# Routing tokens to experts: slot lists from one-hot products instead of scattered stores, and batches taken in a pipeline

## The chip, the cores and the metric

One Trainium2 chip, one of its cores. The metric is the device time of one execution in microseconds (us); three runs of the kernel before gave 6927.42, 6929.27 and 6939.19 us, with a median of 6929.27 us. The engines are named as the profile names them: PE (TensorE matmuls), PEld (its weight loads), DVE (VectorE), ACT (ScalarE), POOL (GpSimd) and SP (the engine that issues most DMAs).

## The reference, cut to what matters

The input `x` is (8, 512, 64, 64) in f32. A layer norm over channels, a fixed up-and-down filter pair with a leaky ReLU between, and a residual give a new `x`; its 8 x 64 x 64 = 32768 pixels are tokens of 512 channels. Each token is normed again and sent to experts:

```
scores = sigmoid(x2 @ gate_w.T)                       # 64 experts in 8 groups of 8
s = scores + gate_b
group_scores = top_k(s per group, 2).sum(-1)          # the best 4 groups are kept
idx = top_k(s, the other groups masked out, 8)        # 8 experts per token
w = scores[idx] / sum(scores[idx]) * 2.5
pos = running count of earlier picks of the same expert, in token order
xb[expert, pos] = token   if pos < 1024, else dropped
h = silu(xb @ w1) * (xb @ w3);  yb = h @ w2           # per expert, 1024 slots
out = token + sum over its 8 picks of yb[expert, pos] * w    (dropped picks give 0)
```

An expert takes the first 1024 tokens that pick it. So once all 64 experts are full, later tokens need no routing at all.

## The kernel before, in words

`metaformer` runs four phases one after the other, each with its own buffers and a barrier between: `conv_phase` (norm, filters, residual; it also fills two scratch tensors with zeros), `route_phase`, `expert_phase` and `finish_phase`.

`route_phase` takes the tokens in batches of 512 (TOK, four tiles of 128 tokens), 64 batches in all and 8 to an image. Its scratch results are `tokens` (each token's row), `normed_rows` (the normed row as an f16 pair, and 64 weights) and `slot_tokens`, a list of 64 x 1024 entries that says which token sits in each slot of each expert; it is first filled with harmless indices past the last token (L924).

One batch goes like this. SP loads 512 pixels x 512 channels (`r_xs`, L929). PE turns them to token rows and multiplies them with the gate weights (`turn`, L995: 16 transposes and 16 f32 products). ACT copies the rows out of PSUM (L972). DVE takes mean and variance (L796, L799), ACT the square root (L974), DVE the normed rows (L807), ACT their f16 part (L977), DVE the remainder (L816), DVE the logits (L812), ACT the sigmoid (L980). DVE then adds the bias, finds each group's two best by one 8-wide sort for each of 32 groups (L823), masks groups, finds the 8 best experts (L846, L849) and the weights (L861). PE counts picks by products with a triangular matrix (L1016, L1019; semaphore `s_p`), DVE turns the counts into slot numbers (L865 to L879), and counts which of the 8 ranks still has a pick that is kept (L889 to L896). For each such rank POOL sends four indirect DMAs (L960), each of which stores 128 token numbers of 4 bytes at 128 slots.

The order is written by hand. Every engine runs through the batches in turn (`batches`, L748), and DVE's list of 104 steps is one chain: the next batch's statistics come after the last step of this one. PE turns batch b+1 only once DVE has the logits of b (L1011). Slot numbers have two buffers: before DVE writes them again (L905) it waits for the scatters of two batches ago.

Each batch also sets a flag (L886) that says whether the batch after next is needed. From the third batch on, an engine reads the flag and jumps over the batch when it is 0; the loop `over_pairs` (L646) holds two batches and jumps back after them. In this execution 28 batches run.

`expert_phase` starts by loading the slot lists (L1131), gathers the rows of an expert's slots, runs the products and scatter-adds the results into `tokens`. `finish_phase` loads the 28 batches of tokens back, turns them to channels on PE and stores them, with the same `batches` and `over_pairs`, and two buffers.

Of the kernel before, what the change touches and what calls it, by code (L numbers as in the profile page):

```python
# [12 lines left out]
P = 128  # L13
# [599 lines left out]
TOK = TB * P  # L613
GROUPS, PICK_GROUPS, TOPK = 8, 4, 8
# [5 lines left out]
LN_T_EPS = 1e-5  # L620

class Steps:
# [5 lines left out]
    def begin(self, index, per):  # L628
        self.base, self.j, self.per = index * per, 0, per
# [6 lines left out]
    def sync(self, settle=False):  # L636


        self.eng.wait_ge(self.sem, self.base + self.j)
        if settle:  # L640
            self.eng.sem_inc(self.passed, 1)

    def end(self):
        assert self.j == self.per, (self.j, self.per)

def over_pairs(eng, flags, images, per_image, pair):  # L646


    with eng.Fori(1, per_image // 2) as i:
        pair(i)  # L650
    with eng.Fori(1, images) as n:  # L651
        go = eng.value_load(flags[0:1, bass.ds(n * per_image, 1)], min_val=0, max_val=1)  # L652
        with eng.If(go):  # L653
            with eng.Fori(0, per_image // 2) as j:  # L654
                pair(n * (per_image // 2) + j)

def route_phase(nc, out, gate_wt, gate_b, consts, xtok, xrows, slots, flags, executed):
# [16 lines left out]
    out_v = out.rearrange("n (k p) h w -> n p k (h w)", p=P)  # L674
    with ExitStack() as ctx:
# [25 lines left out]
        mk, mk16 = sb("mk", [P, TB, E]), sb("mk16", [P, TB, E], F16)  # L701
# [3 lines left out]
        idx = sb("idx", [P, 2, TB, 8], U32)  # L705
        wsel, wsum, winv = sb("wsel", [P, TB, E]), sb("wsum", [P, TB]), sb("winv", [P, TB])
        tid, tid_u = sb("tid", [P, TB]), sb("tid_u", [P, 2, TB], U32)
        gap, gmin = sb("gap", [P, E]), sb("gmin", [P, 1])
        consts_f = sb("consts", [P, consts.shape[1]])
        first_slot, first_tok = consts_f[:, 3 * P:3 * P + E], consts_f[:, 3 * P + E:3 * P + E + TB]  # L710
        empty_f = consts_f[:, 3 * P + E + TB:]
        init_ids = sb("init_ids", [P, E * CAP // P], U32)
# [4 lines left out]
        c_ps = ps("c_ps", [P, 512])  # L717

        s_in, s_prep, s_init, s_gs = sem("inputs"), sem("prepared"), sem("initialised"), sem("gate_sums")
        s_ii, s_dd = sem("cleared"), sem("dve_steps")  # L720
        s_ld = [sem("loaded0"), sem("loaded1")]
        s_t, s_p = sem("turned"), sem("counted")
        s_xt, s_sd, s_xh, s_sg = sem("xt_copied"), sem("std"), sem("x_hi"), sem("scores")
        s_flag, s_pass = sem("flag_set"), sem("pass")
        s_kept = sem("kept_counted")
        kept = sb("kept", [P, TB, TOPK], F16)
        kept_n = sb("kept_n", [1, TOPK])
        some = sb("some_kept", [1, 2, TOPK], I32)
        some_f = sb("some_kept_f", [1, TOPK])
        ranks = sb("ranks", [1, 1])  # L730
        issued_f = sb("issued_f", [1, 2])
        issued = sb("issued", [1, 2], I32)
        s_ranks = sem("ranks_read")
        s_stx, s_str = [sem("xt_stored0"), sem("xt_stored1")], [sem("rows_stored0"), sem("rows_stored1")]
        s_sc = [sem("ids_scattered0"), sem("ids_scattered1")]
        DSTEPS = 104
# [11 lines left out]
        def batches(eng, body):  # L748

            eng.wait_ge(s_prep, 7)
            for b in range(2):
                body(b, b)
                wait(eng, s_flag, b)

            def pair(i):
                for s in range(2):
                    b = i * 2 + s
                    go = eng.value_load(flags[0:1, bass.ds(b, 1)], min_val=0, max_val=1)  # L760
                    with eng.If(go):
                        body(b, s)

                        eng.wait_ge(s_flag, b)
                        eng.sem_inc(s_pass, 1)

            over_pairs(eng, flags, NI, BPI, pair)

        @block.vector
        def _(dve):  # L770
            dve.memset(flags[:], 0).then_inc(s_ii, 1)
            dve.memset(executed[:], 0).then_inc(s_ii, 1)
            dve.memset(g12[:], -BIG).then_inc(s_prep, 1)
            dve.memset(issued_f[:], 0.0).then_inc(s_prep, 1)
            dve.memset(r8[:], -BIG).then_inc(s_prep, 1)
            dve.wait_ge(s_in, 48)
            dve.tensor_copy(tri16[:].rearrange("p a q -> p (a q)"), consts_f[:, 0:2 * P]).then_inc(s_gs, 1)

            dve.tensor_copy(init_ids[:], empty_f).then_inc(s_ii, 1)
            dve.tensor_copy(tid[:], first_tok).then_inc(s_prep, 1)  # L780
# [4 lines left out]
            dve.wait_ge(s_ii, 3)  # L785
            dve.wait_ge(s_gs, 3)
            dve.memset(flags[0:1, 0:2], 1).then_inc(s_prep, 1)

            def body(b, s):
                d = Steps(dve, s_dd)  # L790
                d.passed = s_pass
                d.begin(b, DSTEPS)
                dve.wait_ge(s_ii, b + 3)
                dve.wait_ge(s_xt, b + 1)
                for i in range(TB):
                    d.did(dve.bn_stats(st6[:, i], xt[:, s, i]))  # L796
                d.sync(settle=True)
                for i in range(TB):
                    d.did(dve.bn_aggr(mv[:, i], st6[:, i]))  # L799
                d.sync()  # L800
                at["ve"] = d.did(dve.tensor_scalar(ve[:], mv[:, :, 1], LN_T_EPS, None, ALU.add))
                dve.wait_ge(s_sd, b + 1)
                d.did(dve.reciprocal(rstd[:], sd[:]))
                d.sync()
                wait(dve, s_xh, b)
                for i in range(TB):
                    at["xn"] = d.did(dve.tensor_scalar(xn[:, i], xt[:, s, i], mv[:, i, 0:1], rstd[:, i:i + 1],  # L807
                                                       ALU.subtract, ALU.mult))
                d.did(dve.tensor_scalar(nrstd[:], rstd[:], -1.0, None, ALU.mult))

                for i in range(TB):
                    at["lg"] = d.did(dve.scalar_tensor_tensor(  # L812
                        out=lg[:, i], in0=gsum[:], scalar=mv[:, i, 0:1], in1=g_ps[:, i * E:(i + 1) * E],
                        op0=ALU.mult, op1=ALU.subtract))
                dve.wait_ge(s_xh, b + 1)
                d.did(dve.tensor_tensor(lo_part(s), xn[:], hi_part(s), ALU.subtract))  # L816
                dve.wait_ge(s_sg, b + 1)
                d.did(dve.tensor_tensor(sg[:], sc[:], gb[:].unsqueeze(1).broadcast_to([P, TB, E]), ALU.add))
                d.sync(settle=True)

                for i in range(TB):
                    for g in range(GROUPS):
                        d.did(dve.max(srt[:, i, g], sg[:, i, g * EG:(g + 1) * EG]))  # L823
                d.sync()
                d.did(dve.tensor_tensor(g12[:, :, 0:GROUPS], srt[:, :, :, 0], srt[:, :, :, 1], ALU.add))
                d.sync(settle=True)
                for i in range(TB):
                    d.did(dve.max(v8g[:, i], g12[:, i, 0:GROUPS]))
                d.sync()
                d.did(dve.tensor_copy(r8[:, :, 0:PICK_GROUPS], v8g[:, :, 0:PICK_GROUPS]))  # L830
                d.sync(settle=True)
                for i in range(TB):
                    d.did(dve.match_replace(mr[:, i], r8[:, i], g12[:, i], BIG))
# [11 lines left out]
                for i in range(TB):  # L845
                    d.did(dve.max(v8e[:, i], sm[:, i]))  # L846
# [655 lines left out]
```

## Time and profile before

| | us |
|---|---|
| median of three runs | 6929.27 |
| the profiled execution, first to last instruction (its span) | 7205.7 |
| routing: first DMA of `route_phase` to the load of the slot lists | 1377 |
| busy in the routing: DVE / PE / ACT / POOL | 602 / 305 / 212 / 710 |

The profile is of one execution, and its span is 276 us longer than the median of the runs; the page has no time for that execution beside the span. Durations below are of this execution. A line such as `L960` is a line of the kernel; `x676` is the number of instructions. In a timeline the columns are start in us, duration in us, engine, line, operation, output <- inputs, count, and in brackets how long the engine had been idle and who ended the wait (`issue`: nothing that the profile shows; `remote`: a semaphore whose sender isn't told). PEclk is the granted TensorE clock as a share of 2.4 GHz.

### The profile page before, as it was taken

How to read it: one execution, taken by the hardware profiler on the slowest of the kernel's cores; microseconds unless marked ns; L12 is line 12 of the kernel's file. 1: busy time of each engine (PE TensorE's matmuls, PEld its weight loads, DVE VectorE, ACT ScalarE, POOL GpSimd, SP SyncE). 2: the span in 40 equal slices, each digit the busy share in tenths (PEclk: the TensorE clock that was granted, in tenths of full speed). 3: DMA queues.
4: the chain of work that ended last, by engine and by line, in shares of the span. 5: the costliest groups of instructions: out<-in, count | busy, mean ns of one | idle time of the engine just before them, and what ended most of it. 6: DMA issues, size and time to landing. Idle time of an engine off the chain costs nothing. (4 is left out here: it accounts for less than half of the span.)

```text
span 7205.7 us, 197350 instructions
## 1 busy us (share of the span) xinstructions
PE 5290.9 (73%) x62188; PEld 3696.1 (51%) x62189; DVE 4809.2 (67%) x10522; ACT 3731.1 (52%) x7395; POOL 5025.0 (70%) x4936
## 2 busy tenths in 40 slices
PE   3788888888888888886211122259999999999984
PEld 3666666666666666675211122235555555555544
DVE  8999999999999999886333444634544555445531
ACT  5777777777777777785111111224444444444431
POOL 5778988889989988885565665236666666666641
PEclk9999999999999999998555555579999999999996
DMA  5223223233323323222522212358888888788868
GB/s 122 79 78 85 84 84 85 85 87 90 85 83 85 85 83 85 65 72 88 55 55 62 67 55 74 110 127 176 174 170 172 172 177 177 170 172 172 176 128 315
DMA packets 872328, 822.32 MB, mean 114 GB/s; under 512 B 592019, under 2 KB 658451, under 8 KB 872213
## 3 DMA queue, kind: packets, MB, share of 16 engines
q1 hardware_dynamic: 726656, 505.49, 24.7%
q0 software_dynamic: 143936, 315.03, 21.8%
q14 instruction: 90, 0.73, 0.0%
q10 hardware_dynamic: 1620, 0.64, 0.0%
q8 instruction: 26, 0.43, 0.0%
HBM read 380.23 MB, written 440.75 MB: 114 GB/s over the span
## 5 line engine op out<-in xcount | busy, mean ns | idle before, releaser
L271 POOL TENSOR_TENSOR z_lo<-z_leaky,z_hi 128x1242 f16<-128x1242 f32 x512 | 1321.3, 2581 | 244.6 <-ACT z_hi L339 244.6
L1183 POOL DMA_INDIRECT tokens<-e_y,e_scatter_ids x512 | 797.9, 1558 | 631.2 <-ACT e_y L1229 514.1
L960 POOL DMA_INDIRECT slot_tokens<-r_tid_u,r_idx x676 | 709.8, 1050 | 631.2 <-issue 472.7
L314 ACT ACTIVATE z_relu<-z_ps 128x414 f32<-128x414 f32 x1536 | 788.3, 514 | 425.9 <-PE z_ps L471 410.0
L471 PE MATMUL z_ps<-c_up_cols_hi,v_hi 128*128 128x138 f16 (+1 forms) x5120 | 994.0, 237 | 0.0
L427 DVE SCALAR_TENSOR_TENSOR z_leaky<-z_ps,z_relu 128x414 f32<-128x414 f32 x1536 | 860.3, 580 | 197.3 <-ACT z_relu L314 181.8
L471 PE MATMUL z_ps<-c_up_cols_lo,v_hi 128*128 128x138 f16 (+1 forms) x5120 | 980.6, 232 | 0.0
L471 PE MATMUL z_ps<-c_up_cols_hi,v_lo 128*128 128x138 f16 (+1 forms) x5120 | 979.1, 232 | 0.0
L1296 PE MATMUL e_h_ps<-e_xt_hi,e_w_hi 128*128 128x512 f16 x2048 | 777.1, 379 | 1.0 <-DVE e_xt_lo L1249 1.0
L1296 PE MATMUL e_h_ps<-e_xt_lo,e_w_hi 128*128 128x512 f16 x2048 | 777.0, 379 | 0.0
L1296 PE MATMUL e_h_ps<-e_xt_hi,e_w_lo 128*128 128x512 f16 x2048 | 777.0, 379 | 0.0
L471 PE MATMUL w_ps<-c_down_main_hi,z_hi 128*128 128x64 f16 x4096 | 416.0, 194 | 456.2 <-POOL zc_lo L277 387.1
L1162 POOL DMA_INDIRECT e_rows<-normed_rows,e_gather_ids x512 | 575.1, 1123 | 201.5 <-issue 136.5
L339 ACT ACTIVATE z_hi<-z_leaky 128x1242 f16<-128x1242 f32 x512 | 632.5, 1235 | 129.1 <-DVE z_leaky L431 127.2
L471 PEld LDWEIGHTS w_ps<-c_down_main_hi,z_hi 128*128 128x128 f16 x4096 | 362.3, 98 | 602.0 <-POOL zc_lo L277 355.3
L494 PE MATMUL z_ps<-bias_row,c_bias_ones_hi 128*128 (+1 forms) x1536 | 526.6, 343 | 136.6 <-DVE v_lo L435 133.5
L1207 ACT ACTIVATE e_xt_hi<-e_x_ps 128x512 f16<-128x512 f32 x512 | 304.4, 595 | 584.6 <-PE e_x_ps L1296 571.6
L255 POOL TENSOR_TENSOR xn<-x_ring,stats 128x256 f32 (+1 forms) x512 | 470.6, 919 | 112.7 <-issue 57.5
L471 PEld LDWEIGHTS z_ps<-c_up_cols_lo,v_hi 128*128 128x128 f16 (+1 forms) x5120 | 486.5, 105 | 106.8 <-issue 24.4
L471 PEld LDWEIGHTS z_ps<-c_up_cols_hi,v_hi 128*128 128x128 f16 (+1 forms) x5120 | 483.2, 104 | 58.3 <-issue 1.9
L261 POOL TENSOR_TENSOR xn<-xn,stats 128x256 f32<-128x256 f32 x512 | 410.6, 802 | 109.5 <-POOL xn L255 108.7
L471 PEld LDWEIGHTS z_ps<-c_up_cols_hi,v_lo 128*128 128x128 f16 (+1 forms) x5120 | 486.0, 105 | 0.0
(225 smaller groups left out, 17327.1 us busy)
## 6 DMA issues: line engine op xcount, KB each, us to landing
e_w_f<-w_dram SPq DMA_DIRECT2D x192, 512.0 KB
normed_rows<-zeros SPq DMA_DIRECT2D x132, 576.0 KB, 4.9
tokens<-zeros SPq DMA_DIRECT2D x132, 512.0 KB, 4.8
x_ring<-x_dram SPq DMA_DIRECT2D x128, 512.0 KB, 4.1
out_dram<-out_sb SPq DMA_DIRECT2D x512, 128.0 KB, 2.0
normed_rows<-r_rows SPq DMA_DIRECT2D x28, 1152.0 KB
r_xs<-out_dram SPq DMA_DIRECT2D x29, 1024.0 KB
tokens<-r_xt SPq DMA_DIRECT2D x28, 1024.0 KB
```

Source lines behind the costliest of these rows:

```text
L255: pool.tensor_tensor(xn[:, s], ring[:, slot(g), :], st[:, :, 0:1, :].rearrange("p a b w -> p (a b) w").broadcast_to([P, JG, W]), ALU.subtr ...
L261: pool.tensor_tensor(xn[:, s], xn[:, s], st[:, :, 1:2, :].rearrange("p a b w -> p (a b) w").broadcast_to([P, JG, W]), ALU.mult).then_inc(s ...
L271: pool.tensor_tensor(ZD[1][:, s].rearrange("p a b -> p (a b)"), zk[:, s], ZD[0][:, s].rearrange("p a b -> p (a b)"), ALU.subtract).then_in ...
L314: act.activation(zr[:, c], z_ps[:, c, 0:3 * UP], ACT.Relu, scale=0.2).then_inc(s_zr, 1)
L339: act.activation(ZD[0][:, s].rearrange("p a b -> p (a b)"), zk[:, s], ACT.Copy).then_inc(s_zh, 1)
L427: dve.scalar_tensor_tensor(out=zk[:, s, c * 3 * UP:(c + 1) * 3 * UP], in0=z_ps[:, c, 0:3 * UP], scalar=-CLAMP, in1=zr[:, c], op0=ALU.max, ...
L471: return pe.matmul(dst, a, b, start=first, stop=False, skip_group_check=True)
L494: pe.matmul(z_ps[:, c, 0:nmain * UP], ones_rows, bias_row[:, bass.ds((g % G) * CG + 3 * c, nmain)].unsqueeze(2).broadcast_to([P, nmain, UP ...
L960: pool.indirect_dma_start(slots, bass.IndirectOffsetOnAxis(ap=idx[:, s, i, k:k + 1], axis=0), tid_u[:, s, i:i + 1], None, bounds_check=E * ...
L1162: pool.indirect_dma_start(rows[:, s, t], None, xrows, bass.IndirectOffsetOnAxis(ap=gather_ids[:, s, t:t + 1], axis=0)).then_inc(s_g[s], 16)
L1183: pool.indirect_dma_start(xtok, bass.IndirectOffsetOnAxis(ap=scatter_ids[:, s, t:t + 1], axis=0), yb[:, s, t], None, compute_op=ALU.add).t ...
L1296: return pe.matmul(dst, a, b, start=first, stop=last, skip_group_check=True)
```

## The change

- **Slot lists.** `slot_tokens` is no longer scattered to. A slot number is split into its high byte (0 to 255) and low byte. For a tile of 128 tokens and one rank, POOL writes `is_hi` (token, 256): the token's number + 1 where the column equals the high byte, else 0. DVE or ACT writes `past_lo` (token, 257): a step that changes value at the low byte (0 and 2 by DVE's compare, -1 and 1 by ACT's `Sign`). Their product on PE, summed over all tokens and ranks of four batches in PSUM (two banks, `l_ps`), gives a table whose neighbour differences are 2 x (token + 1) in the right slot. DVE takes the table once per four batches (`list_taken`) and adds it to `listed`; after the last batch it is stored to `slot_tokens` by one DMA. ACT does ranks 0 to 4 (`ACT_RANKS`), DVE ranks 5 to 7. The count of kept picks, the scatters and their bookkeeping go.
- **Pipeline.** Each engine's iteration b now mixes work of several batches: PE turns b+2, makes the lists of b-1, counts b, gates b+2; ACT scores b+1, makes `past_lo` of b, norms b+1, copies b+2 out of PSUM; DVE picks experts for b with the statistics of b+1 and the `past_lo` of b-1 in between; POOL makes `is_hi` of b and the f16 remainder of b+1. SP loads three batches ahead.
- **Small steps.** The two best of a group come from 11 `tensor_tensor` max/min passes over all groups (a tournament) instead of 32 sorts. The normed rows move from DVE to ACT (`Identity` with scale and bias), the f16 remainder from DVE to POOL; one of two masks goes.
- **Blocks.** Four batches (`QB`) form a block: flags are set and read once per block, by its third batch, and the loop body holds four batches, in `route_phase` and in `finish_phase`.

```diff
+QB = 4
+RADIX = 256
+HALVES = 2
+EDGES = RADIX + 1
+ACT_RANKS = 5
-def over_pairs(eng, flags, images, per_image, pair):
-    with eng.Fori(1, per_image // 2) as i:
-        pair(i)
+def over_blocks(eng, flags, images, per_image, block):
+    block(0)
+    def gated(i):
+        go = eng.value_load(flags[0:1, bass.ds(i, 1)], min_val=0, max_val=1)
+        with eng.If(go):
+            block(i)
+    with eng.Fori(1, per_image) as i:
+        gated(i)
...
+        def past_lo_dve(eng, b, s, i, k):
...
+            eng.tensor_scalar(past_lo[:, i, k, 0:EDGES], edges16[:, 0:EDGES], lo_f[:, s, i, k:k + 1], 2.0,
+                              ALU.is_ge, ALU.mult).then_inc(s_bd, 1)
...
         @block.vector
...
+            def list_taken(i):
+                dve.wait_ge(s_oh, i * (QB * TB))
+                dve.tensor_copy(l_sb[:], l_ps[:, :, 0:EDGES]).then_inc(s_ev, 1)
+                dve.tensor_tensor(found[:], l_sb[:, :, 1:EDGES], l_sb[:, :, 0:RADIX], ALU.subtract).then_inc(s_ev, 1)
...
-                    for g in range(GROUPS):
-                        d.did(dve.max(srt[:, i, g], sg[:, i, g * EG:(g + 1) * EG]))
+                j = d.did(dve.tensor_tensor(top4[:], by_group[:, :, 0:4], by_group[:, :, 4:8], ALU.max))
+                k = d.did(dve.tensor_tensor(sec4[:], by_group[:, :, 0:4], by_group[:, :, 4:8], ALU.min))
...
+                stat(b + 1, o, 0)
...
+                dve.wait_ge(s_p, b + 1)
+                j = d.did(dve.tensor_tensor(pos[:], p_ps[:, 0:TB * E].rearrange("p (i e) -> p i e", i=TB),
...
+                j = d.did(dve.tensor_scalar(at_i[:], t8[:], -1.0, None, ALU.add))
+                j = d.did(dve.tensor_scalar(hi_i[:], at_i[:], 8, None, ALU.logical_shift_right))
+                k = d.did(dve.tensor_scalar(lo_i[:], at_i[:], RADIX - 1, None, ALU.bitwise_and))
...
+                at["edge"] = d.did(dve.tensor_scalar(edge[:, s], lo_f[:, s], -1.0, 0.5, ALU.mult, ALU.add))
+                at["lg"] = logits(b + 1, 3)
+                if q == 0 and not first:
+                    list_taken(blk)
...
         @block.gpsimd
-                for k in range(TOPK):
-                    some_k = pool.value_load(some[0:1, s, k:k + 1], min_val=0, max_val=1)
-                    with pool.If(some_k):
-                        for i in range(TB):
-                            pool.indirect_dma_start(slots, bass.IndirectOffsetOnAxis(ap=idx[:, s, i, k:k + 1], axis=0),
+            def iteration(b, blk, q, s):
+                pool.wait_ge(s_dd, step(b, "hi"))
+                for i in range(TB):
+                    wait(pool, s_oh, (b - 1) * TB + i + 1)
+                    for k in range(TOPK):
+                        m = pool.tensor_scalar(is_hi[:, i, k], edges16[:, 1:EDGES], hi_f[:, s, i, k:k + 1],
+                                               tokens[:, q, i:i + 1], ALU.is_equal, ALU.mult)
+                    m.then_inc(s_hi, 1)
+                x_lo(b + 1, 1 - s)
...
         @block.scalar
+            def iteration(b, blk, q, s):
+                deviation(b + 1)
+                scored(b + 1)
+                act.wait_ge(s_dd, step(b, "edge"))
+                for i in range(TB):
+                    wait(act, s_oh, (b - 1) * TB + i + 1)
+                    for k in range(ACT_RANKS):
+                        m = act.activation(past_lo[:, i, k, 0:EDGES], edges16[:, 0:EDGES], ACT.Sign,
+                                           bias=edge[:, s, i, k:k + 1])
+                    m.then_inc(s_ba, 1)
+                normed(b + 1, 1 - s)
+                copied(b + 2, s)
...
+        def list_tile(pe, b, blk, q, i):
+            pe.wait_ge(s_hi, b * TB + i + 1)
+            pe.wait_ge(s_ba, b * TB + i + 1)
+            pe.wait_ge(s_bd, b * BD + (i + 1) * (TOPK - ACT_RANKS))
+            for k in range(TOPK):
+                for h in range(HALVES):
+                    m = pe.matmul(l_ps[:, h, 0:EDGES], is_hi[:, i, k, h * P:(h + 1) * P], past_lo[:, i, k, 0:EDGES],
+                                  start=q == 0 and i == 0 and k == 0, stop=False, skip_group_check=True)
+            m.then_inc(s_oh, 1)
...
         @block.tensor
+            def iteration(b, blk, q, s):
+                turn(b + 2, s)
+                if not isinstance(b, int) or b:
+                    for i in range(TB):
+                        list_tile(pe, b - 1, blk, (q - 1) % QB, i)
+                pe.wait_ge(s_dd, step(b, "mk"))
                 for i in range(TB):
                     for j in range(i + 1):
                         pe.matmul(p_ps[:, i * E:(i + 1) * E], tri16[:, 0 if j == i else 1], mk16[:, j],
...
+                gate(b + 2, s)
```

`turn(b)` waits for `s_xt >= b`: ACT must have copied batch b-1 out of the one PSUM buffer `t_ps`. After the last batch a second block on DVE, PE and SP makes the lists of that batch, adds the fill for empty slots and stores the list.

## Rows read from the trace of the kernel before

**Rows 1.** The page's head, and where the chain of waits begins.
```profile
span 7205.7 us, 197350 instructions
...
7017.55 0.06 issue
```
**Rows 2.** Stages: length, busy us (instructions) of PE, PEld, DVE, ACT, POOL; PEclk; DMA.
```profile
100.00:3300.00 3200.00, 2619.75 (x45716) 2149.67 (x45714) 2943.40 (x5481) 2481.57 (x5477) 2780.77 (x2954) 0.96 0.29 82
3361.00:4738.00 1377.00, 305.41 (x1820) 292.92 (x1820) 602.28 (x3203) 212.20 (x251) 709.77 (x676) 0.52 0.28 69
4800.00:6950.00 2150.00, 2145.75 (x12870) 1092.69 (x12869) 1073.81 (x1485) 899.78 (x1423) 1380.64 (x1107) 1.00 0.81 172
7017.00:7205.00 188.00, 86.05 (x448) 77.53 (x448) 34.27 (x28) 28.66 (x28) 21.20 (x28) 0.69 0.85 313
```
**Rows 3.** Timeline, one batch with all 32 scatters, on DVE and POOL.
```profile
3803.72 2.47 DVE L796 BATCH_NORM_STATS2 r_st<-r_xt 128x6 f32<-128x512 f32 x4 [2.23 <-issue]
...
3836.20 0.74 DVE L861 TENSOR_SCALAR r_rows<-r_wsel,r_winv 128x64 f32<-128x64 f32 x4 [1.22 <-DVE r_winv L858]
...
3848.93 0.42 DVE L865 TENSOR_TENSOR r_pos<-r_p_ps,r_base 128x256 f32<-128x256 f32 x1 [11.99 <-remote]
...
3851.27 0.60 DVE L879 MAX8 r_t<-r_slot 128x8 f32<-128x64 f32 x4
...
3856.90 2.47 DVE L796 BATCH_NORM_STATS2 r_st<-r_xt 128x6 f32<-128x512 f32 x4 [0.95 <-issue]
3857.01 0.97 POOL L960 DMA_INDIRECT slot_tokens<-r_tid_u,r_idx  x1 [11.55 <-issue]
3858.29 0.97 POOL L960 DMA_INDIRECT slot_tokens<-r_tid_u,r_idx  x1 [0.30 <-issue]
```
**Rows 4.** Timeline, three late batches with four or eight scatters, on DVE.
```profile
4620.06 0.38 DVE L799 BATCH_NORM_AGGREGATE r_mv<-r_st 128x2 f32<-128x6 f32 x4
...
4655.26 0.38 DVE L799 BATCH_NORM_AGGREGATE r_mv<-r_st 128x2 f32<-128x6 f32 x4
...
4684.24 0.38 DVE L799 BATCH_NORM_AGGREGATE r_mv<-r_st 128x2 f32<-128x6 f32 x4
```
**Rows 5.** ACT by line, 3200 to 4400 us: xcount, busy us, mean ns, idle before.
```profile
L972 ACT ACTIVATE r_xt<-r_t_ps 128x2048 f32<-128x2048 f32 x20 | 37.5, 1877 | 399.9 <-remote 364.6 <-PE r_g_ps L1003 35.3
L977 ACT ACTIVATE r_rows<-r_xn 128x2048 f16<-128x2048 f32 x19 | 36.3, 1911 | 45.5 <-DVE r_xn L807 45.5
...
L980 ACT ACTIVATE r_sc<-r_lg,r_nrstd 128x64 f32<-128x64 f32 x76 | 20.2, 337 | 0.2
...
L330 ACT ACTIVATE x_hi<-xn 128x256 f16<-128x256 f32 x23 | 9.1, 397 | 0.0
...
L349 ACT ACTIVATE zt_hi<-z_hi 128x80 f16<-128x80 f16 x27 | 7.1, 262 | 0.0
```
**Rows 6.** Timeline, ACT's four sigmoids and four transposes in the routing's last batch.
```profile
4688.31 1.09 PE L1001 MATMUL r_t_ps<-r_consts,r_xs 128*128 128x128 f32 x4 [11.36 <-DVE r_lg L812]
...
4690.48 1.06 ACT L980 ACTIVATE r_sc<-r_lg,r_nrstd 128x64 f32<-128x64 f32 x4
```
**Rows 7.** Timeline, PE's first dense products of the expert stage.
```profile
4776.54 0.58 PE L1296 MATMUL e_h_ps<-e_xt_hi,e_w_hi 128*128 128x512 f16 x1 [0.99 <-DVE e_xt_lo L1249]
...
4780.68 0.38 PE L1296 MATMUL e_h_ps<-e_xt_lo,e_w_hi 128*128 128x512 f16 x1
4780.90 0.38 PE L1296 MATMUL e_h_ps<-e_xt_hi,e_w_lo 128*128 128x512 f16 x1
```
**Rows 8.** POOL's two-input passes in the convolution: ns min/median/max, first and last start.
```profile
L255 POOL TENSOR_TENSOR xn<-x_ring,stats x512: 715/736/1385, 89.2 to 3325.2; 128x256 f32 x128, 128x256 f32<-128x256 f32 x43
...
L271 POOL TENSOR_TENSOR z_lo<-z_leaky,z_hi x512: 2532/2592/2722, 104.4 to 3349.5; 128x1242 f16<-128x1242 f32 x171
```
**Rows 9.** Timeline, DVE's last step in the routing and SP's load of the lists.
```profile
4708.05 0.14 DVE L913 CAST r_issued<-r_issued_f 1x1 int32<-1x1 f32 x1
...
4738.12 0.43 SPq L1131 DMA_DIRECT2D e_ids<-slot_tokens  x1
```

More of the change, by code:

```diff
@@ L746, in lo_part, with blocks, one @@
             return rows[:, s, :, C // 2:C].bitcast(F16)
[L748 to L767, printed above, removed]
+        def blocks(eng, iteration):
+            def one(i):
+                for q in range(QB):
+                    iteration(i * QB + q, i, q, q % 2)
+                eng.wait_ge(s_flag, i + 1)
+                eng.sem_inc(s_pass, 1)
+            over_blocks(eng, flags, NI, BPI // QB, one)
@@ L916, in _, with stat, aggregate @@
-            batches(dve, body)
+            d = Steps(dve, s_dd)
+            d.passed = s_pass
+            def stat(b, s, i):
+                if i == 0:
+                    dve.wait_ge(s_xt, b + 1)
+                    dve.sem_inc(s_pass, 1)
+                return d.did(dve.bn_stats(st6[:, i], xt[:, s, i]))
+            def aggregate(last):
+                d.need(last, settle=True)
+                for i in range(TB):
+                    j = d.did(dve.bn_aggr(mv[:, i], st6[:, i]))
+                d.need(j)
+                return d.did(dve.tensor_scalar(ve[:], mv[:, :, 1], LN_T_EPS, None, ALU.add))
@@ new lines, in scale_cols, with negated, shifts, logits @@
+            def scale_cols(b):
+                dve.wait_ge(s_sd, b + 1)
+                wait(dve, s_xn, b)
+                return d.did(dve.reciprocal(rstd[:], sd[:]))
+            def negated(j):
+                d.need(j)
+                return d.did(dve.tensor_scalar(nrstd[:], rstd[:], -1.0, None, ALU.mult))
+            def shifts(j):
+                d.need(j)
+                return d.did(dve.tensor_tensor(nmr[:], mv[:, :, 0], nrstd[:], ALU.mult))
+            def logits(b, i):
+                if i == 0:
+                    dve.wait_ge(s_g, b + 1)
+                    wait(dve, s_sg, b)
+                return d.did(dve.scalar_tensor_tensor(
+                    out=lg[:, i], in0=gsum[:], scalar=mv[:, i, 0:1], in1=g_ps[:, i * E:(i + 1) * E],
+                    op0=ALU.mult, op1=ALU.subtract))
@@ L918, in _ @@
+            blocks(dve, iteration)
         @block.sync
@@ L941, in body @@
                              xt[:, s]).then_inc(s_stx[s], 16)
-                sp.wait_ge(s_dd, b * DSTEPS + at["weights"])
+                load(b + 3, 1 - s)
+                sp.wait_ge(s_xh, b + 1)
+                sp.wait_ge(s_xl, b + 1)
+                sp.wait_ge(s_dd, step(b, "weights"))
                 sp.dma_start(xrows[bass.ds(b * TOK, TOK), :].rearrange("(i p) c -> p i c", p=P),
                              rows[:, s]).then_inc(s_str[s], 16)
-            batches(sp, body)
+            blocks(sp, iteration)
@@ L1031, in _ @@
+        @block2.tensor
+        def _(pe):
+            pe.wait_ge(s_fin, 1)
+            for i in range(TB):
+                for k in range(TOPK):
+                    for h in range(HALVES):
+                        m = pe.matmul(l_ps[:, h, 0:EDGES], is_hi[:, i, k, h * P:(h + 1) * P], past_lo[:, i, k, 0:EDGES],
+                                      start=False, stop=False, skip_group_check=True)
+            m.then_inc(s_fin, 1)
         @block2.sync
         def _(sp):
[L1033 removed]
+            n = sp.value_load(executed[:], min_val=QB, max_val=NB)
+            sp.wait_ge(s_fin, 10)
+            sp.dma_start(slots.rearrange("(h p l) b -> p h (l b)", h=HALVES, p=P), slot_ids[:]).then_inc(s_sl, 16)
+            sp.wait_ge(s_sl, 16)
```

477 lines of the change are left out of this document (265 added, 212 removed).

## The prediction, made before the result was known

> **What bounds the kernel now.** I read four views in this order. The chain of waits comes first and says little: it begins at 7017 us, in the last phase, because the barriers between phases cut it [rows 1]. So the stages have to be read one by one. The table of stages shows that the convolution is DVE's (2943 of 3200 us busy), that the experts are PE's (2146 of 2150 us, at a granted clock of 1.00, which is the 2.4 GHz level), and that in the routing no engine is busy much over half of the 1377 us: POOL 710, DVE 602, PE 305, at a mean granted clock of 0.52, close to the 1.2 GHz level [rows 2]. The change touches this stage, and a little the last one (188 us).
>
> The timeline of one batch shows what sets its pace. From statistics to statistics it takes 53.2 us (3803.72 to 3856.90). DVE has the weights at 3836.9 and then stands idle for 11.99 us before the slot numbers; POOL stands idle for 11.55 us before its next scatter, and then sends one every 1.28 us [rows 3]. So 32 scatters cost 41 us, and a wait of about 11.5 us follows in which both engines stand. In late batches with four or eight scatters left, a batch takes 35.2 and 29.0 us [rows 4]: that is DVE's chain alone. The routing's 676 scatters [rows 2] are about 17 full batches and 11 short ones.
>
> **Which time the sum is made against.** The span is 7205.7 us, the median of the runs 6929.27: 276 us less, and the page shows no time for this execution beside its span. The gap must lie in stages that could run faster. The experts can't (PE 99.8% busy at the full clock). The convolution could give at most the 8% in which DVE is idle. What is left is the routing, where DVE, POOL and SP stand together for no reason that the profile names ("remote", "issue") while scatters are out. I take that wait, 17 x 11.55 = 196 us, as absent from the timed runs. It is argued from the gap, not shown. The routing before is then 1377 - 196 = 1181 us in the timed runs, 42 us a batch; the bounds are 1377 - 276 = 1101 us and 1377 us.
>
> **The change, part by part.** *Removed:* all 676 scatters, the ranks' count with its product, and the wait for scatters of two batches ago. POOL's 710 us of issuing go with them, and with them what paces the stage. What is late next isn't DVE's sum: its 602 us are 21.5 us a batch [rows 2], the steps that move off it and those that it gains (12 compares over 257 columns a batch, six passes over 512 columns every four batches) come to about the same, and a tournament of 11 passes replaces 32 sorts on a stretch that waits for ACT anyway. I cost these edits at nothing as long as DVE has under 35 us a batch; if that cover went, each us of them would count 27 times.
>
> *A ring of three engines takes the pace.* In the new order one turn of it is: DVE's last logits of batch b+1, then ACT (scores b+1, `Sign` b, norm b+1, copy b+2), then PE (turn b+3, which needs that copy; lists of b; counts of b+1), then DVE from slot numbers of b+1 to logits of b+2. None of these can start before the one ahead of it, since each engine runs in program order. PE's gate products lie beside ACT's part, SP's loads and stores a batch ahead.
>
> ACT's part. Scores: four sigmoids, 1.06 us [rows 6]. `Sign`, 20 instructions of 257 columns: 256 columns took 0.397 us, and a scalar read from memory adds 0.09 (64 columns with one took 0.337, 80 without took 0.262) [rows 5], so 0.49 busy; the four sigmoids overlap by 0.10 each (4 x 0.337 - 1.06, over 3), so 0.39 apiece and 7.8 us. Bounds: 0.30 without the surcharge, 0.49 without the overlap, 6.0 to 9.8 us. Norm: four `Identity` of 512 columns; between 256 columns (0.397) and 2048 (1.911) [rows 5] that is 0.61, with two scalars and the overlap 0.69, so 2.8 us. The f16 copy 1.91 and the copy from PSUM 1.88 [rows 5]. Sum 15.5 us, bounds 13.5 to 17.7.
>
> PE's part. Turn: four transposes end within 1.09 us at the low clock [rows 6]; 16 are 3.7 us, 2.0 at the high one, 4.4 if nothing overlaps. Lists: 64 products of 257 columns. At the start of the experts the first ten dense products of 512 columns came 0.41 us apart and the next 0.22 [rows 7]: the clock was at 1.2 GHz for the first 4 us of dense work and at 2.4 GHz then. A product of 257 columns is half of that, 0.21 or 0.11. All low is 13.7 us, all high 6.9. I take low for the first 4 us (19 products) and high for the other 45: 8.9 us, since `turn` leaves PE where the experts' transposes left it. Counts: 14 products of 64 columns, 0.7 us (0.4 to 1). Sum 13.3, bounds 9.3 to 19.1.
>
> DVE's part. Slot numbers to the best-8: from 3848.93 to 3851.87, eleven steps, 2.9 us [rows 3]. Then 16 smaller steps up to the logits, at most 0.27 each as those eleven, at least 0.08: 1.3 to 4.3, taken 2.5. Sum 5.4, bounds 4.2 to 7.2. With half a us for five handoffs the ring is 15.5 + 13.3 + 5.4 + 0.5 = 34.7, taken 35 us; bounds 27 to 44.
>
> POOL lies beside it: 32 `is_hi` of 256 columns and one remainder of 2048. Two-input passes took 0.736 us at 256 and 2.592 at 1242 [rows 8], so 0.25 plus 1.88 ns a column. With one input I take 0.6, between 0.49 (half the slope) and 0.74; the row's longest is 1.385. The remainder is 4.1 us, together 23 us. The lists need `is_hi` of their last tile some 27 us after the logits; up to 0.9 us apiece POOL hides.
>
> On this the Trainium skill ("GPSIMD Engine Reference", section 4.1 and the specifications) speaks both ways: elementwise work with one input runs at about line rate there, but GpSimd shares its SBUF interfaces with VectorE and loses when VectorE reads two inputs. The rows show a typical 0.736 us beside a DVE that is 92% busy, so mostly no loss, and 1.385 us at worst. By the loss alone POOL would become the pace, which is the last rival below.
>
> *The stage.* Its head (inputs, first turn, first batch) I put at 45 us, its end at 60: leaving the loops and the barriers takes 30 us today (4708.05 to 4738.12) [rows 9] and stays, and POOL's last `is_hi` (20 us) and the second block (compares, 64 products, nine passes, one store: 20 us) come, 10 us of it beside each other. Between them lie 27 turns: 45 + 27 x 35 + 60 = 1050 us. Against 1377 in the profiled execution that is 327 us less; against 1181 in the timed runs 131 us less: 6929 - 131 = 6798, forecast 6800 us.
>
> *Blocks.* The loops now jump back once in four batches, not two. With few scatters the batch with the jump takes 35.2 and the other 29.0 us [rows 4], so a jump costs 6.2. In the ring DVE's jump lies where it waits for ACT, PE's beside ACT's part, so I cost it at nothing; uncovered it would be 6 x 6.2 = 37 us. The Trainium skill ("Runtime: NRT & Kernel Launch", Instruction fetch mechanics) says that a taken branch breaks the sequential prefetch and has to wait for the fetch of its target; the alternation in these rows agrees with it, and by it a longer body makes no jump cheaper. In the last phase the jumps are as rare, within 10 us. The 28 batches stay 28: they are seven blocks, and the third batch of the seventh is the one whose count ended the loop before.
>
> **The rivals.** *The wait of 11.5 us is in the timed runs too.* For it: it stands in the trace, and nothing shows it absent. Against it: then 276 us have to come out of the convolution and the last phase. The gain is the whole 327: 6602 us.
>
> *A short ring.* The clock is high before the lists begin, and the unseen steps lie at their lower bounds: 30 us a turn, stage 915, gain 266: 6663 us. For it: PE works twice in a turn (gate, then turn and lists). Against it: 0.52 on average in a stage where it runs turn and gate back to back.
>
> *A cold ring.* The clock stays at the low level through the lists (13.7 us, turn 4.4): 40.3 us a turn, stage 1193, 12 us slower: 6941 us. For it: the same 0.52. Break-even is (1181 - 105) / 27 = 39.9 us a turn.
>
> *POOL takes the pace.* An `is_hi` of 1.25 us, near the longest row, gives 32 x 1.25 + 4.1 + 1 = 45 us a turn, stage 1320, 139 us slower: 7068 us. It decides above 0.93 us, and the kernel is slower than before above 1.09. For it: two operations with two scalars from memory in one instruction, a form that no row here has. Against it: 0.74 with two tensor inputs.
>
> *The change runs more than it says:* one block more would be 4 x 35 us plus four batches of the last phase (188 / 28 each): 6965 us. The count above speaks against it.
>
> **How the numbers follow.** Forecast 0.48, within 6740 to 6880 by its own terms; wait in the timed runs 0.13; short ring 0.15; cold ring 0.13; POOL 0.09; more blocks 0.02. From 6600 to 6950 only POOL, the blocks and the outer parts of the first and third rival are left out, about 0.2. A difference under 0.2% (14 us) can't be told from none. Faster: nearly all of the forecast, both fast rivals and a third of the cold ring, 0.79; same 0.05; slower 0.16.
>
> **What would show it.** In the trace after: no `slot_tokens` DMA but one; a batch period near 35 us with ACT's copy, PE's first transpose, the last list product, DVE's slot numbers and the next sigmoid following on one another; PE's list products 0.21 us apart at first and 0.11 later; POOL's passes near 0.6 us and idle between batches; a span much closer to the timed runs. It is wrong if DVE never waits in a batch (its sum is the bound), if POOL never rests, or if the routing's shrinking in the trace is found whole in the timed runs.

## The result, and the profile after

The changed kernel takes 7206.07 us (7195.96 to 7213.15), the kernel before 6928.35 in the same comparison: a ratio of 1.0398, 95% interval 1.0383 to 1.0413. It is slower by 278 us where 131 us less were forecast. Its profiled execution took 7204.54 us with a span of 7202.9, so the trace after can be read as a timed run.

First the head of the page, then the table of stages (length, busy us and instructions of PE, PEld, DVE, ACT and POOL, granted clock, DMA share, GB/s), to be held against [rows 1] and [rows 2].

```profile
span 7202.9 us, 198548 instructions
...
3353.00:4745.00 1392.00, 619.37 (x3632) 527.23 (x3632) 505.48 (x2605) 523.86 (x937) 1227.92 (x925) 0.62 0.19 69
100.00:3300.00 3200.00, 2618.78 (x45832) 2148.51 (x45830) 2949.11 (x5493) 2487.90 (x5491) 2794.47 (x2963) 0.96 0.29 82
4800.00:6950.00 2150.00, 2150.00 (x12909) 1095.27 (x12906) 1075.62 (x1490) 903.36 (x1428) 1376.37 (x1107) 1.00 0.81 173
7017.00:7202.00 185.00, 89.36 (x448) 80.51 (x448) 34.29 (x28) 28.66 (x28) 21.24 (x28) 0.68 0.88 318
```

The convolution, the experts and the last phase stand as they did. In the routing POOL is now busy in 1228 of 1392 us; no other engine reaches half. What the engines wait for there, 3400 to 4650 us (engine, line and releaser: us in total, times, longest), and the line that makes POOL busy (ns min/median/max, first and last start):

```profile
ACT r_sc L1073 <- DVE r_lg L844: 646.7, 26, 25.4
DVE r_pos L957 <- PE r_p_ps L1167: 549.1, 26, 21.4
PE r_l_ps L1118 <- POOL r_is_hi L1052: 345.1, 52, 7.7
```
```profile
L1052 POOL TENSOR_SCALAR r_is_hi<-r_edges,r_hi_f,r_consts x896: 1207/1214/2026, 3391.6 to 4719.4; 128x256 f16<-128x256 f16 x180
```

Read backwards: ACT waits for DVE's logits, DVE for PE's counts, PE for POOL's `is_hi`, and POOL waits little. The timeline of one batch shows the same turn in order of time, as [rows 3] did before.

```profile
3861.50 4.06 POOL L1040 TENSOR_TENSOR r_rows<-r_xn,r_rows 128x2048 f16<-128x2048 f32 x1
3861.66 3.50 PE L1118 MATMUL r_l_ps<-r_past_lo,r_is_hi 128*128 128x257 f16 x16 [5.98 <-POOL r_is_hi L1052]
3864.99 0.46 PE L1164 MATMUL r_p_ps<-r_mk,r_tri 128*128 128x64 f16 x10
...
3865.60 0.42 DVE L957 TENSOR_TENSOR r_pos<-r_p_ps,r_base 128x256 f32<-128x256 f32 x1 [21.25 <-PE r_p_ps L1167]
...
3869.62 0.17 DVE L996 TENSOR_SCALAR r_edge<-r_lo_f 128x32 f32<-128x32 f32 x1
3869.79 39.91 POOL L1052 TENSOR_SCALAR r_is_hi<-r_edges,r_hi_f,r_consts 128x256 f16<-128x256 f16 x32 [4.24 <-DVE r_edge L996]
3870.02 1.06 ACT L1073 ACTIVATE r_sc<-r_lg,r_nrstd 128x64 f32<-128x64 f32 x4 [24.94 <-DVE r_lg L844]
...
3883.73 1.86 ACT L1064 ACTIVATE r_xt<-r_t_ps 128x2048 f32<-128x2048 f32 x1
3885.65 3.48 PE L1138 MATMUL r_t_ps<-r_consts,r_xs 128*128 128x128 f32 x16 [8.52 <-ACT r_xt L1064]
3888.96 3.71 PE L1118 MATMUL r_l_ps<-r_past_lo,r_is_hi 128*128 128x257 f16 x32
3900.23 3.62 PE L1118 MATMUL r_l_ps<-r_past_lo,r_is_hi 128*128 128x257 f16 x16 [7.56 <-POOL r_is_hi L1052]
3909.67 4.06 POOL L1040 TENSOR_TENSOR r_rows<-r_xn,r_rows 128x2048 f16<-128x2048 f32 x1
```

A turn is POOL's 32 passes (39.9 us, 1.25 apart), the last tile's products, which can't start before the last pass (3.5), the counts behind them on PE (0.4), and DVE from slot numbers to `edge` (4.2), after which POOL may go on: 48 us. The remainder (4.06) lies beside the last 8 us. (1392 - 105) / 27 = 47.7 us a turn, with the prediction's 105 us for head and end.

### The profile page after: what moved, and what is told of

Read it like the earlier page. It is cut to its first block and busy times, and to the rows that moved or that the text cites. A ratio compares the mean times of both kernels' runs of the same rounds, so it can differ in the third digit from the quotient of the medians.

```text
span 7202.9 us, 198548 instructions
## 1 busy us (share of the span) xinstructions
PE 5597.1 (78%) x64000; PEld 3925.3 (54%) x64001; DVE 4709.7 (65%) x9924; ACT 4043.1 (56%) x8081; POOL 5546.2 (77%) x5185
## 5 line engine op out<-in xcount | busy, mean ns | idle before, releaser
L1052 POOL TENSOR_SCALAR r_is_hi<-r_edges,r_hi_f,r_consts 128x256 f16<-128x256 f16 x896 | 1111.0, 1253 | 116.7 <-DVE r_edge L996 80.4
L1118 PE MATMUL r_l_ps<-r_past_lo,r_is_hi 128*128 128x257 f16 x1728 | 289.5, 342 | 358.5 <-POOL r_is_hi L1052 358.5
```

What stands on the lines that cost most here:

```text
L1052: m = pool.tensor_scalar(is_hi[:, i, k], edges16[:, 1:EDGES], hi_f[:, s, i, k:k + 1], tokens[:, q, i:i + 1], ALU.is_equal, ALU.mult)
```

## The experiments

The kernel before takes 6909 to 6916 us in these comparisons; ratios are to it. "Routing" is the length from the stage's first load to the load of the lists in the profiled execution.

| run | us | ratio (95%) | routing us |
|---|---|---|---|
| before again | 6910.74 | 1.0003 (0.9987 to 1.0019) | 1112 |
| copy first | 7213.93 | 1.0439 (1.0410 to 1.0468) | 1403 |
| two ranks on DVE | 6945.19 | 1.0038 (1.0022 to 1.0055) | 1136 |
| cheap pass | 6771.45 | 0.9790 (0.9765 to 0.9815) | 950 |
| four ranks on DVE | 6732.35 | 0.9734 (0.9706 to 0.9763) | 929 |
| four ranks, copy first | 6691.63 | 0.9671 (0.9648 to 0.9694) | 875 |
| and counts before lists | 6644.59 | 0.9604 (0.9586 to 0.9621) | 834 |
| and `x_lo` on DVE | 6591.46 | 0.9539 (0.9523 to 0.9555) | 789 |
| and a sixth rank on ACT | 6587.18 | 0.9527 (0.9511 to 0.9543) | 771 |

Routing and time move together: four ranks on DVE have 183 us less routing than before and 177 us less time. The rest of the span isn't quite constant: in the profiled executions of this table it takes 5793 to 5816 us, so differences under some 20 us say little.

**The kernel before, once more.** No edit.

> The kernel before, once more, for its profiled execution's own time beside its span. If the 276 us are a wait that only a traced execution has: span about 7206 us, the profiled execution's own time close to it, and the timed run about 6929. If the page's span and time are two different executions' and the tracing adds nothing: the profiled execution's own time about 6930 or the span about 6930.

The profiled execution took 6907.22 us with a span of 6905.4: the second alternative, with both figures short. Profiling adds nothing to the time of this execution; the one shown ahead of the prediction was longer than the timed runs. Its routing, and the scatters' line (busy us, mean ns, idle before) of the execution shown before and of this one:

```profile
3346.00:4458.00 1112.00, 300.18 (x1820) 289.46 (x1820) 595.52 (x3203) 212.24 (x251) 700.15 (x676) 0.53 0.43 85
```
```profile
L960 POOL DMA_INDIRECT slot_tokens<-r_tid_u,r_idx x676 | 709.8, 1050 | 631.2 <-issue 472.7 <-DVE r_st L796 75.5 <-DVE r_xn L807 68.8
```
```profile
L960 POOL DMA_INDIRECT slot_tokens<-r_tid_u,r_idx x676 | 700.1, 1036 | 376.3 <-issue 240.4 <-DVE r_xn L807 67.8 <-DVE r_st L796 63.2
```

POOL idles 255 us less between the same 676 scatters: the wait of 11.55 us a batch [rows 3] is not in this execution, and through the full batches a scatter follows the last every 1.28 us from batch to batch. DVE waits here for the scatters of two batches ago (L905, 174 us in 14 waits), so POOL's issuing sets the pace. The routing before is then 1112 us, not 1377, and the 280 us that the changed kernel has more account for its 278 us. What held that one execution up stays open.

**Four of eight `is_hi` ranks on DVE.**

```
-                    for k in range(TOPK):                 # POOL
+                    for k in range(TOPK - HI_DVE):        # HI_DVE = 4
...
+                                for k in range(TOPK - HI_DVE, TOPK):     # DVE, with its list compares
+                                    is_hi_by(dve, o, (q - 1) % QB, u // (TOPK - ACT_RANKS), k).then_inc(s_bd, 1)
```

> Four of the eight is_hi ranks of every tile go from POOL to DVE. Theory (is_hi on POOL sets the pace at 1.21 us apiece): POOL falls to 16 x 1.21 + 4.1 = 23.5 us a turn, the ring of ACT, PE and DVE (35 us by the prediction's terms) takes over, 27 x (47.5 - 35) = 338 us less, about 6870 us, between 6820 and 6950. Rival A (the ring itself takes 45 us or more and POOL only fills its waits): within 30 us of 7206. Rival B (DVE's sum is close behind POOL's): 16 compares of 0.3 us more on DVE give 27 x 4.8 = 130 us more, about 7330.

6732 us: the theory's direction, but below its range and 138 us under its figure. The ring has 31.2 us and not 35, which is 103 us in 27 turns, and the experiments' comparisons run some 15 us lower; the remaining 20 are not accounted for. Rivals A and B are out. The stage, and one turn on ACT, PE, DVE and POOL:

```profile
3347.00:4276.00 929.00, 530.14 (x3632) 491.40 (x3632) 715.13 (x3053) 523.92 (x937) 701.63 (x477) 0.66 0.29 104
```
```profile
3855.02 20.67 POOL L1061 TENSOR_SCALAR r_is_hi<-r_edges,r_hi_f,r_consts 128x256 f16<-128x256 f16 x16 [6.52 <-DVE r_edge L1005]
3855.23 1.06 ACT L1082 ACTIVATE r_sc<-r_lg,r_nrstd 128x64 f32<-128x64 f32 x4 [5.17 <-DVE r_lg L850]
3856.20 8.09 ACT L1110 ACTIVATE r_past_lo<-r_edges,r_edge 128x257 f16<-128x257 f16 x20
3864.19 2.91 ACT L1089 ACTIVATE r_xn<-r_xt,r_nmr,r_rstd 128x512 f32<-128x512 f32 x4
3867.14 1.91 ACT L1094 ACTIVATE r_rows<-r_xn 128x2048 f16<-128x2048 f32 x1
3868.95 1.86 ACT L1073 ACTIVATE r_xt<-r_t_ps 128x2048 f32<-128x2048 f32 x1
3870.96 3.65 PE L1147 MATMUL r_t_ps<-r_consts,r_xs 128*128 128x128 f32 x16 [8.62 <-ACT r_xt L1073]
3874.40 7.33 PE L1127 MATMUL r_l_ps<-r_past_lo,r_is_hi 128*128 128x257 f16 x64
3881.57 0.45 PE L1173 MATMUL r_p_ps<-r_mk,r_tri 128*128 128x64 f16 x10
3882.18 0.42 DVE L966 TENSOR_TENSOR r_pos<-r_p_ps,r_base 128x256 f32<-128x256 f32 x1 [1.58 <-PE r_p_ps L1176]
3886.38 1.06 ACT L1082 ACTIVATE r_sc<-r_lg,r_nrstd 128x64 f32<-128x64 f32 x4 [5.08 <-DVE r_lg L850]
```

This is the ring of the prediction, link by link: 15.6 us of ACT, 3.65 of transposes, 7.33 of lists, half a us of counts, 4.2 of DVE; 31.2 from sigmoid to sigmoid. POOL now rests 6.5 us.

**The copy first, alone.** ACT's copy of b+2 goes ahead of its `Sign` passes.

```
                 scored(b + 1)
+                copied(b + 2, s)
                 act.wait_ge(s_dd, step(b, "edge"))
...
-                copied(b + 2, s)
```

> On ACT the copy of batch b+2 out of PSUM goes ahead of the Sign passes and the norm of the turn, so that PE can turn some 13 us earlier; POOL's work stays. Theory (POOL's is_hi sets the pace): no more than 15 us off 7206. Rival (the ring ACT, PE, DVE sets the pace): its turn shrinks by up to 12 us, 27 x 12 = 324 us, about 6880, and at least 100 us less than 7206.

7213.93: no gain, as the theory has it. PE has the transposes 7 us after POOL's first pass of the turn, not 16 as in the timeline above, and stands before POOL all the same:

```profile
3858.53 40.04 POOL L1052 TENSOR_SCALAR r_is_hi<-r_edges,r_hi_f,r_consts 128x256 f16<-128x256 f16 x32 [4.03 <-DVE r_edge L996]
...
3865.66 3.62 PE L1138 MATMUL r_t_ps<-r_consts,r_xs 128*128 128x128 f32 x16
...
3898.70 3.62 PE L1118 MATMUL r_l_ps<-r_past_lo,r_is_hi 128*128 128x257 f16 x16 [5.98 <-POOL r_is_hi L1052]
```

**The price by form.** One form per rank, all on POOL (`ed` are the column numbers, `hs` the high bytes, `tk` the token's number). The lists are stored from `empty`, the spare rows' numbers, and not from what the products find, so this kernel leaves out part of the work; its one run took 7082.04 us, a mixture of all these prices, and is not in the table.

```
+    pool.tensor_scalar(is_hi[:, i, 0], ed, hs[:, 0:1], tk, ALU.is_equal, ALU.mult)
+    pool.tensor_scalar(is_hi[:, i, 1], ed, hs[:, 1:2], None, ALU.is_equal)
...
+    pool.tensor_tensor(is_hi[:, i, 6], ed, hs[:, 6:7].broadcast_to([P, EDGES - 1]), ALU.subtract)
+    m = pool.tensor_scalar(is_hi[:, i, 7], ed, hs[:, 7:8], 3.0, ALU.is_equal, ALU.mult)
```

> One profile, for the price of is_hi's form; the lists are filled with the spare rows' numbers and not with what the products find, so only the routing's rows are to be read. Each of the eight ranks of a tile is built in another form on POOL: as it is (two operations, two scalars from memory), one operation with a scalar from memory, two operations with constants, one with a constant, two halves of 128 columns, f32 input, one operation with two tensor inputs, two operations with one scalar from memory. If the second operation makes 1.21 us: the one-operation forms take 0.5 to 0.7 and all two-operation forms 1.2. If the scalars from memory make it: the constant forms take 0.6 and the one-operation form with a scalar from memory 0.9 or more. If the f16 input makes it: the f32 form takes 0.6. If it is a fixed cost per instruction: the halves take over 0.9 each; if columns: 0.65 to 0.75 each. The form with two tensor inputs should take 0.74, as the kernel before showed for that.

The forms have lines of their own (ns min/median/max):

```profile
L1053 POOL TENSOR_SCALAR r_is_hi<-r_edges,r_hi_f,r_consts x112: 1211/1218/1441, 3383.4 to 4598.5; 128x256 f16<-128x256 f16 x112
L1054 POOL TENSOR_SCALAR r_is_hi<-r_edges,r_hi_f x112: 913/920/1305, 3384.6 to 4599.7; 128x256 f16<-128x256 f16 x112
L1055 POOL TENSOR_SCALAR r_is_hi<-r_edges x112: 1072/1072/1217, 3385.6 to 4600.7; 128x256 f16<-128x256 f16 x112
L1056 POOL TENSOR_SCALAR r_is_hi<-r_edges x112: 849/850/1117, 3386.8 to 4601.9; 128x256 f16<-128x256 f16 x112
L1057 POOL TENSOR_SCALAR r_is_hi<-r_edges,r_hi_f,r_consts x112: 795/797/1111, 3387.8 to 4602.8; 128x128 f16<-128x128 f16 x112
...
L1059 POOL TENSOR_SCALAR r_is_hi<-r_consts,r_hi_f x112: 1212/1217/1507, 3389.7 to 4604.4; 128x256 f16<-128x256 f32 x112
L1060 POOL TENSOR_TENSOR r_is_hi<-r_edges,r_hi_f x112: 602/609/769, 3390.8 to 4605.5; 128x256 f16<-128x256 f16 x112
L1061 POOL TENSOR_SCALAR r_is_hi<-r_edges,r_hi_f x112: 1132/1137/1302, 3391.5 to 4606.1; 128x256 f16<-128x256 f16 x112
```

No single suspect makes the 1.22 us. Even the plainest form, one operation with a constant, takes 0.85; a second operation adds 0.22 (constants), the two scalars from memory 0.15, f32 input nothing. From 128 to 256 columns 0.42 us come, 3.3 ns a column. Only the subtraction of two tensors costs the 0.6 that the prediction took. All forms with one tensor compare, and the one with two tensors subtracts, so what the comparison itself costs isn't separated.

**Two ranks on DVE** (HI_DVE = 2), to find the law of the turn.

> Two of eight is_hi ranks on DVE instead of four, so that POOL keeps 24 passes. From the trace of the changed kernel a turn that POOL paces is its passes and then what hangs on the last of them (last list tile 3.5 us, counts, DVE up to edge: about 8 us): 32 x 1.25 + 8 = 48. Theory: 24 x 1.25 + 8 = 38 us, above the ring's 31, so 27 x 7 = 189 us more than the four-rank version, 6920 us (6880 to 6950). Rival A (POOL's sum alone paces: 24 x 1.25 + 4.1 = 34 us): 6815. Rival B (what helped was not POOL's load but DVE's part of the list tiles coming earlier, half of it enough): within 30 us of 6732.

6945.19, inside the theory's range; both rivals (6815, 6732) are out. POOL's passes start 38.97 us apart, where 24 x 1.25 + 8 gives 38:

```profile
3860.87 30.45 POOL L1061 TENSOR_SCALAR r_is_hi<-r_edges,r_hi_f,r_consts 128x256 f16<-128x256 f16 x24 [3.92 <-DVE r_edge L1005]
...
3899.84 30.11 POOL L1061 TENSOR_SCALAR r_is_hi<-r_edges,r_hi_f,r_consts 128x256 f16<-128x256 f16 x24 [4.49 <-DVE r_edge L1005]
```

**The changed kernel with passes at the price taken.** Here too the lists are stored from `empty`.

```
-    m = pool.tensor_scalar(is_hi[:, i, k], edges16[:, 1:EDGES], hi_f[:, s, i, k:k + 1],
-                           tokens[:, q, i:i + 1], ALU.is_equal, ALU.mult)
+    m = pool.tensor_tensor(is_hi[:, i, k], edges16[:, 1:EDGES],
+                           hi_f[:, s, i, k:k + 1].broadcast_to([P, EDGES - 1]), ALU.subtract)
...
-            dve.tensor_scalar(slot_ids[:], listed[:], 0.5, -1.0, ALU.mult, ALU.add).then_inc(s_fin, 1)
+            dve.tensor_scalar(slot_ids[:], empty, 0.5, -1.0, ALU.mult, ALU.add).then_inc(s_fin, 1)
```

> The changed kernel with each is_hi pass replaced by a subtraction of two tensors on POOL, 0.62 us apiece: the price that the prediction took (0.6), all else in place. The lists are filled with the spare rows' numbers, so the time is read in the routing. Theory (the price of is_hi alone was wrong): the turn falls to the ring's 31 to 35 us, the routing to 1040 us or less, the time to 6730 to 6840. Rival (something else of the new order also costs): a turn over 38 us, over 6920.

6771.45 (two runs), inside the forecast's own 6740 to 6880: with this one term as it was taken, the time comes out as forecast. What lies behind the routing takes as long as in the changed kernel (2456 and 2458 us), so the difference is the routing's. The stage has 950 us with POOL busy in 646 of them:

```profile
3357.00:4307.00 950.00, 527.56 (x3632) 488.51 (x3632) 823.89 (x2605) 523.93 (x937) 645.72 (x925) 0.66 0.28 102
```

**Four ranks and the copy first.**

> Four ranks on DVE, and on ACT the copy ahead of the Sign passes, the edit that by itself did nothing. Theory (with POOL relieved the ring of ACT, PE and DVE, 31.1 us, sets the pace): the transposes (3.65 us) go beside the Sign passes and the turn falls until POOL's passes hold it again, 16 x 1.3 + 8 = 28.8: 27 x 2.3 = 62 us less, about 6670. Rival (the ring isn't what paces there, POOL or DVE is): within 20 us of 6732.

6691.63, 41 us less by the edit that alone did nothing: with POOL relieved the ring paces. It gives less than the 62 expected: the passes, here 1.31 to 1.37 apart, hold the turn at 29.2 us in the mean of 27, not 28.8, and the last list tile waits for POOL again:

```profile
3857.50 21.88 POOL L1061 TENSOR_SCALAR r_is_hi<-r_edges,r_hi_f,r_consts 128x256 f16<-128x256 f16 x16 [4.77 <-DVE r_edge L1005]
...
3879.51 3.10 PE L1127 MATMUL r_l_ps<-r_past_lo,r_is_hi 128*128 128x257 f16 x16 [3.15 <-POOL r_is_hi L1061]
```

**Counts before lists**, on top of that.

```
                 turn(b + 2, s)
-                if not isinstance(b, int) or b:
-                    for i in range(TB):
-                        list_tile(pe, b - 1, blk, (q - 1) % QB, i)
                 pe.wait_ge(s_dd, step(b, "mk"))
...
                 m.then_inc(s_p, 1)
+                ...the three lines of the lists...
                 gate(b + 2, s)
```

> As the copy-first version with four ranks on DVE, and on PE the counts of a batch go ahead of the list products of the batch before, so that the slot numbers wait for no list. Theory: the lists leave the ring; what is left are sums: POOL 16 x 1.3 + 4.1 = 25 us, DVE 18 + 4.8 = 23, PE 19, ACT 19. A turn of 25 to 27 us, 27 x 5 = 135 us under 6732, about 6590, between 6560 and 6640. Rival (the lists wait on DVE's or ACT's tiles and hold the next turn through their buffers): no better than the copy-first version alone.

6644.59: 47 us less, so the lists did leave the ring, and 55 us over the figure. The plain turn takes 26.3 us, within the 25 to 27 expected, but the mean of the 27 is 27.6, which is some 35 of the 55 us. A turn in which one block ends and the loop jumps to the next takes 35.1 us (slot numbers at 3683.30 and 3718.43). DVE stands there with no releaser, 5 times in 3450 to 4150 us:

```profile
DVE r_sg L894 <- issue: 28.6, 5, 7.3
```

The changed kernel has the same waits (25.1 us, 5), but its turns all take 47.3 to 48.3 us: there they lie beside POOL's passes. One of DVE's smallest steps is part of each turn of 26.3 us, beside POOL's remainder:

```profile
3886.80 4.07 POOL L1049 TENSOR_TENSOR r_rows<-r_xn,r_rows 128x2048 f16<-128x2048 f32 x1
...
3887.16 3.72 DVE L844 TENSOR_TENSOR r_nmr<-r_mv,r_nrstd 128x4 f32<-128x4 f32 x1
```

**The remainder `x_lo` on DVE**, on top of that.

```
-                x_lo(b + 1, 1 - s)                        # POOL
...
+                dve.wait_ge(s_xh, b + 1)
+                dve.tensor_tensor(lo_part(s), xn[:], hi_part(s), ALU.subtract).then_inc(s_xl, 1)
```

> From the counts-before-lists version: the remainder x_lo goes from POOL (4.06 us) back to DVE. In that version's trace the turn is 26.3 us, DVE is busy in 24 of them, and one tiny DVE step a turn (128x4, elsewhere 0.14 to 0.4 us) lasts 3.7 to 3.9 us, ending where POOL's x_lo ends. Theory (DVE stands there because POOL's two-input pass holds what they share): 3.7 us of DVE go and 2.3 us of x_lo on DVE come, 24.9 us a turn, 27 x 1.4 = 38 us under 6645, about 6605, and the tiny steps fall to 0.4 us or less. Rival (the long row is a wait of another cause and stays): 26.3 + 2.3 = 28.6 us a turn, about 6705.

6591.46 against about 6605: the theory. The step that was lengthened (median 3718 ns in the run above) is short again, so the long row was no wait of its own:

```profile
L844 DVE TENSOR_TENSOR r_nmr<-r_mv,r_nrstd x29: 142/3718/3777, 3377.3 to 4138.7; 128x4 f32<-128x4 f32 x29
```
```profile
L844 DVE TENSOR_TENSOR r_nmr<-r_mv,r_nrstd x29: 139/145/164, 3371.4 to 4096.0; 128x4 f32<-128x4 f32 x29
```

**A sixth rank on ACT** (ACT_RANKS = 6), on top of that.

> From the version with x_lo on DVE: ACT takes a sixth of the eight past_lo ranks from DVE. Theory (DVE's own sum now paces): 4 compares of 0.3 us go, 23.7 us a turn, 27 x 1.2 = 32 us less than the version before, about 6575. Rival (ACT, whose sum rises by 4 x 0.4 us to about 21, or POOL with 16 x 1.3 paces): no less than the version before, or more.

6587.18: 4 us less where 32 were expected, and the intervals overlap. In the profiled executions DVE's busy time in the routing falls by 26 us (685 to 660) and the routing by 18 (789 to 771), while the rest of the span is 16 us longer. So the times don't tell the theory from its rival, and what paces this version wasn't settled. These last two versions beat both kernels, by 4.6 to 4.7% of the kernel before.

## Why the prediction was wrong

**The failed step is the price of POOL's pass**: "With one input I take 0.6, between 0.49 (half the slope) and 0.74". It is 1.21 at the median and 1.25 from start to start, outside the bounds. POOL's passes set the pace in place of the ring: 48 us a turn. The two-input rows [rows 8] were no bound for it: the form has two operations and two scalars from memory, no row of before had it, and the working scaled by inputs. The same [rows 8] showed a longest pass of 1.385, and the line's mean was 0.92 beside the median of 0.736 that was read as "mostly no loss". The range should have reached the longest, and POOL taking the pace deserved more than 0.09. The Trainium skill ("GPSIMD Engine Reference", section 4.1) says of elementwise add, multiply and max that work with one input runs at roughly line rate on GpSimd. For the comparison here the measurement differs: a pass with one tensor and a constant takes 850 ns, the two-tensor subtraction 609. Nor is it contention with DVE: the shortest of 896 passes takes 1.207, and in the turn shown DVE stands idle from 3892.5 to 3913.6 while POOL's passes come 1.20 us apart:

```profile
3892.89 16.81 POOL L1052 TENSOR_SCALAR r_is_hi<-r_edges,r_hi_f,r_consts 128x256 f16<-128x256 f16 x14
```

**The break-even was too high as well.** "Up to 0.9 us apiece POOL hides" sums POOL's work and forgets what hangs on the last pass: last list tile, counts, DVE, 8 us before POOL may begin again, beside which the remainder is free. With these 8 us and the ring of 31.2, POOL hides (31.2 - 8) / 32 = 0.72 us a pass. With 48 us in place of 45 a turn, 27 x 3 = 81 us more than the 7068 of the rival in which POOL takes the pace. The other 69 come from the kernel before, 1112 us of routing and not 1181: 7068 + 81 + 69 = 7218, for 7206 measured.

**The ring was right, and a little shorter than forecast**: ACT 15.6 us (15.5 forecast), transposes 3.5 to 3.65 (3.7), counts 0.5 to 0.7 (0.7), DVE 4.2 to 4.4 (5.4), lists 7.33 (8.9). The four-rank version shows that ring. The lists' 64 products come 0.115 us apart there, at a granted clock of 0.99, the 2.4 GHz level, from the first on, as the short ring had it; in the changed kernel, behind a wait for POOL, 16 take 3.62 at a granted clock of 0.50, the 1.2 GHz level.

**The time that the sum is made against** was right in direction: the wait of 11.55 us is absent from the execution taken again, which took as long as the timed runs. It was mis-sized: 196 us taken, 265 measured (1377 to 1112). That is 69 us against the change; the shorter ring is some 100 us for it. By luck the two nearly cancel, which is why the cheap pass lands at 6771 beside 6800.

**Blocks, head and end** came as forecast: the turn of 47.7 us that 105 us for head and end leave is the 48 that the timeline shows, and no turn is longer than 48.3 us for a jump. Without that cover the jump does count, as the version with counts before lists shows. The mechanism that decided was named as a rival, POOL taking the pace, with its place; its chance and its size were wrong.

## What to carry to other kernels

When work moves to an engine in a form of instruction that the trace doesn't show, take the price from the longest row of that engine and not from a scaled typical one, and work out what the kernel does at that price first. For an engine off the path, sum not only its own work but the chain from its last instruction back to its first: that chain counts in every turn. And an edit that does nothing alone (the copy first) can be worth 41 us once what hid it is gone.

## What was not expected of the hardware

- On POOL a comparison over 256 columns with one tensor and a constant takes 0.85 us, with two operations and two scalars from memory 1.22, a subtraction of two tensors 0.61; the same two-operation pass takes 0.34 on DVE (median of 448 in the version with `x_lo` on DVE).
- In the version with counts before lists a DVE step of four columns a partition, begun 0.36 us into POOL's 4.07 us remainder, lasts 3.72 us and ends with it (3890.88 and 3890.87). The Trainium skill ("SBUF — State Buffer", Who interferes with whom) says that some VectorE steps, those with two SBUF inputs among them, share a pair of ports with GpSimd and that whichever starts first keeps it for its whole instruction; the row agrees. With the remainder on DVE the reverse shows: POOL's longest `is_hi` rises to 3414 ns, from 2327 in the version before that edit. One such pass, at 3879.35, lasts 3.32 us beside DVE's remainder (3879.38, 2.28 us); that it starts 0.03 us earlier and is held all the same is not explained by the order of starts.
- One execution of the kernel before had 265 us more of routing than another on the same instructions, in waits to which the profile gives no cause.
